# An LSTM and GRU kernel whose rough steps take their input products from exact four-step products that are kept

### What is the reference?

```python
def step(carry, xw_t):                      # LSTM; xw_t = x_t @ Wx + b
    prev_h, prev_c = carry
    a = xw_t + prev_h @ Wh                  # 512 -> 4 * 512
    i, f, o = (jax.nn.sigmoid(a[:, k * Hdim:(k + 1) * Hdim]) for k in range(3))
    g = jnp.tanh(a[:, 3 * Hdim:])
    next_c = f * prev_c + i * g
    return (o * jnp.tanh(next_c), next_c), ...

def step(h, inp):                           # GRU
    x_t, prop = inp
    comb = jnp.concatenate([x_t, h], axis=-1)
    z, r = jax.nn.sigmoid(comb @ Wz + bz), jax.nn.sigmoid(comb @ Wr + br)
    h_cand = jnp.tanh(jnp.concatenate([x_t, r * h], axis=-1) @ Wh + bh)
    h_new = (1.0 - z) * h + z * h_cand
    h_next = jnp.where(prop, jnp.tanh(h_new @ Wp + bp), h_new)   # prop: each fourth step
    return h_next, h_new

x = x + lstm(x, cond, ...)
x = x + gru(x, cond, ...)
```

### What does the change do?

For the 20 rough LSTM steps the input products are made with both halves of weights and input, for four steps at once (128 columns a matmul, into the banks of the GRU), one gate each loop step, five steps ahead. ScalarE adds the bias and writes them to SBUF, four tiles of 128x128 each; a rough step adds its state product to them on VectorE. They are stored too, so 40 steps are kept in place of 20, and LSTM steps 64 to 103 take their input products from DRAM. The input is loaded in four chunks and scaled by ScalarE; each LSTM gate has a weight scale of its own, made when its two pieces have come; the pieces' maxima and splits are moved to other steps, and their places in the arena change.

```diff
 
-MAX_STEPS = range(0, PIECES - LSTM_PIECES)
-SCALE_STEP = MAX_STEPS.stop
-SPLIT_STEPS = range(SCALE_STEP + 1, SCALE_STEP + 1 + PIECES - LSTM_PIECES)
+LSTM_X_RAW = (10, 11, 12, 13)
+LSTM_H_RAW = (8, 9, 14, 15)
+
+
+BLOCK = CHUNK
+WIDE = LSTM_ROUGH
+LEAD = 5
+WIDE_COLS = BLOCK * SEGS
+
+
+EARLY_MAX = (6, 0)
+H_LOW_STEPS = {0: 2, 1: 3, 5: 0, 9: 1}
+MAX_STEPS = {2: 1, 3: 2, 4: 3, 6: 4, 7: 5}
+SCALE_STEP = 8
+HIGH_STEPS = {SCALE_STEP + 1 + j: j for j in range(GRU_PIECES)}
+LOW_STEPS = {SCALE_STEP + 2 + j: j for j in range(GRU_PIECES)}
+BIAS_STEP = LSTM_ROUGH - 4
+
+WIDE_SPLITS = {0: 2, 3: 3, 7: 4}
+X_ORDER = (1, 2, 3, 0)
 
...
-    FIRST_KEPT = LSTM_STEPS - (LSTM_WARM - LSTM_ROUGH)
+    FIRST_KEPT = LSTM_STEPS - LSTM_WARM
...
+        def x_sums(i):
+
+            return shared[:, i % (2 * BLOCK)]
...
+        def lstm_alone(i):
+
+            return LSTM_ROUGH <= i < FIRST_KEPT
...
         def scale_of(i):
 
-            n = 2 if i == gru_h(C_) else int(i >= LSTM_PIECES)
+
+            n = 5 if i == gru_h(C_) else i % 4 if i < LSTM_PIECES else 4
             return weight_scale[:, n:n + 1]
+
+        def raw_slot(i):
+
+            if i < LSTM_PIECES:
+                return LSTM_X_RAW[i] if i < 4 else LSTM_H_RAW[i - 4]
+            return i + SHIFT
...
+            chunk = L // X_CHUNKS
+            for c in range(X_CHUNKS):
+                sp.dma_start(xs[:, c * chunk:(c + 1) * chunk].rearrange("p l n s -> p (l n s)"),
+                             x[:, c * chunk * COLS:(c + 1) * chunk * COLS]).then_inc(loaded_x[c], 16)
+
+            def load(i):
+                sp.dma_start(arena[:, raw_slot(i), :], weights[:, i * PIECE:(i + 1) * PIECE]).then_inc(loaded[i], 16)
+
+            for k in range(4):
+                load(k)
+                load(4 + k)
+            load(LSTM_PIECES + EARLY_MAX[0])
+            for j in range(4):
+                sp.wait_ge(wx_low, j + 1)
+                load(LSTM_PIECES + j)
+            for n, j in enumerate((4, 5)):
+                sp.wait_ge(wh_low, n + 1)
+                load(LSTM_PIECES + j)
+
+            kept_steps = LSTM_WARM
+            for b in range(LSTM_ROUGH // BLOCK):
+                sp.wait_ge(wide_taken, 4 * (b + 1))
+                if b:
+                    sp.wait_ge(x_stored, 16 * b)
+                first = b % 2 * BLOCK
+                sp.dma_start(kept_store[:, b * BLOCK * KEPT:(b + 1) * BLOCK * KEPT],
+                             shared[:, first:first + BLOCK].rearrange("p t g n s -> p (t g n s)")).then_inc(x_stored, 16)
+            for n in range(LSTM_ROUGH, kept_steps):
+                sp.wait_ge(x_taken, 4 * (n - LSTM_ROUGH + 1))
+                sp.wait_ge(x_stored, 16 * stores_before(n))
                 sp.dma_start(kept_store[:, n * KEPT:(n + 1) * KEPT],
                              kept[:, n % KEPT_RING].rearrange("p g n s -> p (g n s)")).then_inc(x_stored, 16)
-            sp.wait_ge(x_stored, 16 * kept_steps)
...
+            def lstm_wide(q):
+
+                b, k = divmod(q, 4)
+                pe.wait_ge(wide_ready, b + 1)
+                if q < 4:
+                    pe.wait_ge(wx_low, k + 1)
+                else:
+                    pe.wait_ge(wide_taken, q - 3)
+                for m in range(N):
+                    for n in range(N):
+                        for w in range(2):
+                            for part_of_x in range(2):
+                                ins = mm(ps[:, 4 + k, m * WIDE_COLS:(m + 1) * WIDE_COLS],
+                                         part(lstm_x(LSTM_ORDER[k]), w)[:, n * D + m * P:n * D + (m + 1) * P],
+                                         wide_parts[:, b % 2, n, part_of_x, :], start=m == n == w == part_of_x == 0,
+                                         stop=m == n == N - 1 and w == part_of_x == 1)
+                ins.then_inc(wide_mm, 1)
+
             def lstm_x_products(i):
...
 
             pe.wait_ge(identity_made, 1)
-            max_spread(0)
-            max_spread(1)
-            lstm_x_products(0)
+            for n in range(3):
+                max_spread(n)
+            for k in range(2):
+                lstm_wide(k)
+                max_spread(3 + k)
+            lstm_wide(2)
+            lstm_wide(3)
+            lstm_wide(4)
             for i in range(STEPS + 1):
                 if state_first(i):
...
                 for g in gru_at(i):
                     gru_rz(g)
-                for _ in lstm_at(i):
-                    lstm_h_products(i)
+                if i:
+                    for _ in lstm_at(i):
+                        lstm_h_products(i)
                 for g in gru_at(i):
                     gru_c(g)
-                if i + 1 < FIRST_KEPT:
+                if i == SCALE_STEP:
+
+                    pe.wait_ge(wide_taken, (SCALE_STEP + LEAD) // 4 * 4)
+                    max_spread(5)
+                if i == SCALE_STEP + 1:
+                    pe.wait_ge(max_read, 6)
+                if i + LEAD < WIDE:
+                    lstm_wide(i + LEAD)
+                if lstm_alone(i + 1):
                     lstm_x_products(i + 1)
                 for g in gru_at(i):
                     if gru_prop(g):
                         gru_p(g)
-                if i == SCALE_STEP:
-                    max_spread(2)
                 if i + 1 == GRU_LATE:
-                    pe.wait_ge(low_made, PIECES)
-                    pe.wait_ge(gru_ready, 1)
+                    pe.wait_ge(wg_low, GRU_PIECES)
+                    pe.wait_ge(gru_bias, 1)
                 for g in gru_at(i + 1):
...
-            def high(i):
-                act.wait_ge(scales, 1 + int(i >= LSTM_PIECES))
-                if i >= SHIFT:
-                    act.wait_ge(low_made, i - SHIFT + 1)
-                nc.scalar.activation(part(i, 0), arena[:, i + SHIFT, :], ACT.Identity,
-                                     scale=scale_of(i)).then_inc(high_made, 1)
+            def high(i, done):
+                nc.scalar.activation(part(i, 0), arena[:, raw_slot(i), :], ACT.Identity, scale=scale_of(i)).then_inc(done, 1)
+
+            def lstm_high(k):
+                act.wait_ge(scales, k + 1)
+                high(k, wx_high)
+                high(4 + k, wh_high)
+
+            def gru_high(j):
+                act.wait_ge(scales, 5)
+
+                if j < SHIFT:
+                    act.wait_ge(wh_low, 3 + j)
+                else:
+                    act.wait_ge(wg_low, j - SHIFT + 1)
+                high(LSTM_PIECES + j, wg_high)
+
+            def wide_take(q):
+
+                b, k = divmod(q, 4)
+                g = LSTM_ORDER[k]
+                first = b % 2 * BLOCK
+                act.wait_ge(wide_mm, q + 1)
+                if q < 4:
+                    act.wait_ge(bias_made, k + 1)
+                if b >= 2:
+                    act.wait_ge(x_stored, 16 * (b - 1))
+                    act.wait_ge(gate_sum, 4 * BLOCK * (b - 1))
+                for m in range(N):
+                    ins = nc.scalar.activation(
+                        shared[:, first:first + BLOCK, k, m, :],
+                        ps[:, 4 + k, m * WIDE_COLS:(m + 1) * WIDE_COLS].rearrange("p (t s) -> p t s", t=BLOCK),
+                        ACT.Identity, bias=bias[:, g * N + m:g * N + m + 1])
+                ins.then_inc(wide_taken, 1)
 
             def tanh(dst, src, scale):
                 return nc.scalar.activation(dst, src, ACT.Tanh, scale=scale)
 
...
+            lstm_high(0)
+            lstm_high(1)
+            lstm_high(2)
+            wide_take(0)
+            lstm_high(3)
+            wide_take(1)
+            wide_take(2)
+            wide_take(3)
...
                         gru_p(g)
-                if i in SPLIT_STEPS:
-                    high(LSTM_PIECES + SPLIT_STEPS.index(i))
+                if i + LEAD - 1 < WIDE:
+                    wide_take(i + LEAD - 1)
+                if i in HIGH_STEPS:
+                    gru_high(HIGH_STEPS[i])
...
+            def split_wide(b):
+
+                first = WARM_X + b * BLOCK
+                chunk = L // X_CHUNKS
+                pool.wait_ge(x_scaled, max(X_ORDER.index(l // chunk) for l in (first, first + BLOCK - 1)) + 1)
+                if b >= 2:
+                    pool.wait_ge(wide_mm, 4 * (b - 1))
+                src = xs[:, first:first + BLOCK].rearrange("p t n s -> p n t s")
+                hi, lo = (wide_parts[:, b % 2, :, w, :].rearrange("p n (t s) -> p n t s", t=BLOCK) for w in range(2))
+                split(src, hi, lo, wide_split, wide_ready, b + 1)
+
...
-            v.tensor_scalar(flat, flat, state_scale[:], None, ALU.mult).then_inc(x_scaled, 1)
-
-
-            for i in range(LSTM_PIECES):
-                last = piece_largest(i)
-            chain(last)
...
+            flat = xs[:].rearrange("p l n s -> p (l n s)")
+            chunk = L // X_CHUNKS
+            for c in range(X_CHUNKS):
+                dve.wait_ge(loaded_x[c], 16)
```

(122 more changed lines are left out.)

165 lines of the change are left out of this document (84 added, 81 removed).

### What does the profiler show before the change?

The page is one execution under the profiler, slowest core; times in us unless marked ns, Lnnn a source line. Parts: engine busy times, 40 slices in busy tenths (PEclk is TensorE's granted clock), DMA queues, the critical chain, the costliest instruction groups (busy, mean ns, idle before and its releaser), DMA issues.

```text
span 1247.1 us, 81157 instructions; the slowest of 8 cores (1240.5 to 1247.1 us)
## 1 busy us (share of the span) xinstructions
PE 1117.5 (90%) x37908; PEld 1106.8 (89%) x37908; DVE 870.2 (70%) x2307; ACT 395.4 (32%) x1070; POOL 266.8 (21%) x623
## 2 busy tenths in 40 slices
PE   0056579999999999999999999999999999999995
PEld 0046579999999999999999999999999999999994
DVE  4998778888767756656556656656656668877885
ACT  0243543333223223223222222222222234444441
POOL 0000012211111212222222222222222222322221
PEclk9985579999999999999999999999999999999998
DMA  9900000000000000000000000000000001111100
GB/s 283 346 14 3 2 4 22 30 30 30 21 21 22 30 30 4 13 5 13 5 13 13 4 13 5 13 13 6 13 5 13 4 22 38 39 38 38 38 13 13
DMA packets 11000, 39.89 MB, mean 32 GB/s; under 512 B 1440, under 2 KB 1440, under 8 KB 8608
## 3 DMA queue, kind: packets, MB, share of 16 engines
q1 hardware_dynamic: 10656, 34.63, 8.3%
HBM read 25.18 MB, written 9.44 MB: 28 GB/s over the span
## 4 chain that ended last, share of the span: by engine, by line
PE 82%; DVE 11%; ACT 3%; DMA 1%; issue 1%; SPq 0%; DVEq 0%
PE ps L400 82%; DVE arena L931 3%; DVE piece_max L881 3%; DVE pre L957 2%; DMA xs<-in_x 1%; ACT arena L584 1%; ACT gates L588 1%; DVE largest L904 1%; DVE cell L993 0%; DVE xs L911 0%; ACT tanh_c L588 0%; DVE v_ L988 0%; DVE ps L957 0%; DVE g_pre L957 0%; ACT g_gates L588 0%
## 5 line engine op out<-in xcount | busy, mean ns | idle before, releaser
L400 PE MATMUL ps<-x_parts,arena 128*128 128x64 f16 (+1 forms) x17344 | 529.7, 192 | 37.6 <-DVE pre L957 23.4
L400 PEld LDWEIGHTS ps<-x_parts,arena 128*128 128x128 f16 x17344 | 514.3, 98 | 41.4 <-issue 34.7
L400 PE MATMUL ps<-h_parts,arena 128*128 128x64 f16 (+1 forms) x12032 | 372.2, 192 | 20.2 <-DVE h_parts L1007 9.5
L400 PEld LDWEIGHTS ps<-h_parts,arena 128*128 128x128 f16 x12032 | 358.7, 99 | 23.6 <-DVE h_parts L1007 11.0
L957 DVE TENSOR_REDUCE g_pre<-ps 128x128 f32<-128x384 f32 (+1 forms) x286 | 153.3, 537 | 229.8 <-PE ps L400 227.9
L957 DVE TENSOR_REDUCE pre<-ps 128x128 f32<-128x384 f32 (+1 forms) x416 | 214.7, 527 | 48.5 <-PE ps L400 47.1
L588 ACT ACTIVATE g_gates<-g_pre,back_half 128x128 f32<-128x128 f32 x176 | 70.7, 402 | 416.5 <-DVE g_pre L957 416.5
L588 ACT ACTIVATE gates<-pre,back_half 128x128 f32<-128x128 f32 x312 | 125.4, 402 | 216.8 <-DVE pre L957 216.7
L400 PE MATMUL ps<-g_parts,arena 128*128 128x64 f16 (+1 forms) x4592 | 149.3, 192 | 4.8 <-DVE g_parts L1072 3.6
L400 PEld LDWEIGHTS ps<-g_parts,arena 128*128 128x128 f16 x4592 | 140.0, 98 | 6.3 <-DVE g_parts L1072 4.0
L767 POOL TENSOR_TENSOR keep<-za,h 128x128 f32<-128x128 f32 x66 | 31.1, 471 | 305.8 <-ACT za L627 305.8
(11 more groups left out here) (102 smaller groups left out, 838.9 us busy)
## 6 DMA issues: line engine op xcount, KB each, us to landing
arena<-in_weights SPq DMA_DIRECT2D x15, 1024.0 KB, 33.3
kept_store<-kept SPq DMA_DIRECT2D x20, 256.0 KB, 2.3
kept<-kept_store SPq DMA_DIRECT2D x20, 256.0 KB, 2.7
xs<-in_x SPq DMA_DIRECT2D x1, 4096.0 KB, 16.7
out<-y SPq DMA_DIRECT2D x16, 256.0 KB, 2.0
h_raw<-in_h SPq DMA_DIRECT2D x1, 2.0 KB, 1.6
bias_raw<-in_biases SPq DMA_DIRECT2D x1, 16.0 KB, 2.9
```

The lines of the kernel that those rows point to most:

```text
L400: ins = mm(slots(b)[:, 1:1 + parts, m, :], part(piece, w)[:, n * D + m * P:n * D + (m + 1) * P], state[:, n, 0:parts, :], start=first and ...
```

### How long did it take before?

| | before |
|---|---|
| median of 3 runs | 1247.65 us (1247.41 to 1248.19) |
| the profiled execution | 1248.94 us, span 1247.1 us on the slowest core |
| PE busy | 1117.5 us (90%), 37908 matmuls |
| DVE busy | 870.2 us (70%) |
| ACT busy | 395.4 us (32%) |
| POOL busy | 266.8 us (21%) |
| chain that ended last | PE 82%, DVE 11%, ACT 3%, DMA 1%, issue 1% |
| DMA | 39.89 MB; weights 15 x 1 MB, x 4 MB in 16.7 us, kept tiles 20 x 256 KB out and back |

### What was predicted before the run?

TensorE was taken to bound the kernel from the twentieth step on, weight preparation and the serial step ahead of that; 1247.65 - 68 - 13 = 1166 us, forecast 1167 us, range 1150 to 1188.

### Faster or slower?

The edit saved 6.4% of the run time.

The changed kernel takes 1168.74 us, the median of 8 runs (1165.32 to 1171.15), beside 1247.92 us before in the same runs: a ratio of 0.9357, with a 95% interval of 0.9341 to 0.9372. The forecast was 1167 us, range 1150 to 1188.

A forecast was written before the change was run, and what follows sets the result against it.

The forecast's parts named there:

- The main cause: 20 more steps take LSTM input products from DRAM: 20 x 3.42 = 68 us less, all on TensorE's chain.
- The stages ahead: Weight preparation, first state and rough steps, ahead of the full steps: about 13 us gained in all.
- the first step at about 66 us: Start of the kernel: maxima per chunk and splits per gate bring the first state from 74.4 to about 66 us.
- 90 us to 16 rough steps: Rough steps: TensorE 5.4 us, VectorE as long, ScalarE slightly longer, so 16 steps take some 90 us instead of 95.
- wide products in place of narrow ones: Rough steps: the 64-matmul narrow input product becomes 64 matmuls of 128 columns, 3.5 us behind 1.9 us of state product.
- The clock: Rough steps: wide products should lift it from 0.50; if not, 16 steps take 176 us, kernel about 1260; slower 0.02.

### Why was the prediction right?

**The main cause.** Twenty steps of the main stretch (64 to 83) take their LSTM input products from DRAM and leave out 128 of 456 matmuls, in a stretch where TensorE is busy 99% of the time. The prediction gave this 68 us, from 13.30 us a step with all products and 9.88 us without. The trace has 265.8 us for these steps before and 196.8 us after on the same core: 69 us. With only this part undone, everything else left as changed, the kernel took 1240.65 us, a ratio of 0.9891 to the kernel before beside 0.9357 for the whole change, which is 67 us. The 40 tiles brought back (20 before) cost nothing that shows: the later 20 steps, which did it already, take 196 to 199 us in both kernels.

**The stages ahead.** The prediction gave them 13 us. They give 13.0 us on the slowest core and 19.1 us on one without the long stop described below. So the sum came out on the slowest core by luck, as two mis-sized terms and an omission behind it cancel:

- It put the first step at about 66 us instead of 74.4. The first sum of step 0 is at 68.4 us on the slowest core (75.0 before): 6.7 us gained, not 8.4. The weights' maxima and the splits stand in a chain on VectorE until 63.5 us, and two more maxima, 4.5 us together, push the step to 68. Without these two the step could gain at most about 1.9 us, since its fourth sum, at 69.6 us, needs input products that reach SBUF at 67.7 us. Which of the edits ahead of the first step gives its 7 to 8 us was not tested.
- It gave 90 us to 16 rough steps, on the ground that ScalarE, with a copy out of PSUM and a weight piece, would be slightly longer than TensorE's 5.4 us. That term is mis-sized: in a step with a weight piece, four gates at 0.40, a tanh of 0.31, the copy at 1.13 and the piece at 2.02 us make 5.1 us of ScalarE, and the step is 5.17 us, set by TensorE (1.60 + 3.57 us) and VectorE together. From the state of step 0 to that of step 16 it is 84.8 us on a core with a short stop (95.5 us before), and 89.9 us on the slowest.
- It did not see a stop. TensorE stands still in the ninth wide product (one gate's input products for four steps) for 0.7 to 3.8 us on every core, with nothing that it waits for in the profile, and on four cores the clock falls to 0.50 after it; step 4 takes 10.98 us on the slowest instead of about 5.2. With one 1 MB store of kept products sent some 10 us later the stop was at most 0.45 us, and in a pair on one chip the kernel took 1167.5 us instead of 1172.15, with overlapping intervals (ratios 0.9287 to 0.9338 and 0.9319 to 0.9363).

**What makes the rough steps shorter** was not asked closely enough. Seven of the sixteen rough steps went from 6.90 to 5.1 us, which is 12.7 us and so the larger part of the early gain. The prediction spread a gain of 5 us over all sixteen (95 to 90 us) and spoke of wide products in place of narrow ones. The cause is an order: ScalarE's high half of a weight piece (2.0 us) stood just in front of VectorE's low half (2.35 us) on the serial chain, and is now made a step ahead. That edit alone in the kernel before took it from 1254.2 to 1242.2 us with these steps at 5.29 us, at a granted clock of 0.51. The order was not undone in the changed kernel, so there it is inferred from the same seven steps, 35.7 us with the whole change and 35.8 us with the order alone. The wide products do not make the steps shorter: steps 1 to 8, in which no high half stood in front of a low one, take 43.1 us before and 43.9 us after on a core with a short stop. They merely fit into time in which TensorE was idle, and halving them (the input's low half left out) gave 0.2 us a step.

**The clock** was named as the risk, and the forecast that the wide products would keep it up came true: 1.00 from 64 to 85 us and from 100 to 150 us on the slowest core, where before it was 0.50 from 84 to 170 us. It was no source of gain by itself, as the kernel at 0.51 with the other order shows. It mattered for the wide products: from start to start a 128-column matmul takes 56 ns at 1.00 (3.57 us for 64, where 3.5 us had been estimated) and 106 ns at 0.50 after the stop (4.87 us for 46). By these, a wide product at 0.50 would take an estimated 6.8 us. The Trainium skill, "TensorE: Matmul & The Clock Gate", section "Wait — 56ns, not 53.3ns?", gives about 56 ns at full clock and about 107 ns at half: the trace agrees, with 56 and 106 ns.

### What carries over to other kernels?

Where one engine is busy 99% of a stretch, price what the change takes out of a step by two stages of the same trace that differ in just that: it gave 68 us for 69. Where steps are serial, look first at whether two engines work one behind the other on something that could have been ready a step earlier: moving it was worth 12 us in the kernel before, while the whole rebuilt start brought 13 us on the slowest core and 19 us on one without the long stop. New bulk transfers beside a busy TensorE are to be checked for stops of the kind "issue" (idle time in which the engine waited for nothing that the profile shows) at the same instruction on all cores, as sending one store some microseconds later all but ended them here.

### What was not expected of the hardware?

- A stop of TensorE with no wait in the profile, at the same matmul on all eight cores, in both profiled executions of the changed kernel: over 3 us on cores whose DMA engines move 333 to 339 GB/s around it, 0.7 to 1.3 us at 175 to 238 GB/s (first execution), and 0 to 0.45 us once the 1 MB store is sent later. With half of the matmuls in each wide product and the store in its usual place there was no such stop. The profile has a DMA queue of kind instruction, 278 packets and 4.55 MB in the span of the slowest core, 16.4 KB each, 6 of them between 60 and 100 us. The Trainium skill, "Runtime: NRT & Kernel Launch", section "Instruction fetch mechanics", says that each engine's instructions are fetched by DMA in blocks of 16 KiB and that the crossing from one to the next is mostly hidden. The size agrees with the packets, 16.4 KB each. That a late block is what TensorE waits for at this matmul is argued from this and not shown; the runs show that a stop of more than half a microsecond needs the data traffic and that traffic alone does not make it. What singles out this matmul stays open.
- Right after idle time TensorE can be slower than the granted clock says. The first wide product of core 0 takes 6.52 us, 102 ns a matmul, and the next 3.73 us:

```profile
38.74 6.52 PE L498 MATMUL ps<-g_both,arena 128*128 128x128 f16 x64 [2.06 <-DVE arena L1077]
...
47.03 3.73 PE L498 MATMUL ps<-g_both,arena 128*128 128x128 f16 x64 [1.72 <-DVE arena L1077]
```

The windows view gives a granted clock of 1.00 for the first of them:

```profile
38.00:46.00 8.00, 6.58 (x65) 6.43 (x65) 7.65 (x11) 3.89 (x2) 0.00 (x0) 1.00 0.99 344
```

Whether the array or something else set this pace, such as the 344 GB/s of DMA in the same stretch, no run here tells.

- A product of 64 matmuls of 32 columns takes 1.89 us at a granted clock of 0.50 (before, 83.5 us) and 1.75 us at 1.00 (after): so narrow, it hardly feels the clock, and a clock of 0.50 in the rough steps of before can have cost little.
